# Contexts turned in squares of 32 on VectorE, scores from four row tiles of TensorE

### What does this kernel compute?

```python
Q = jnp.einsum('btx,dx->btd', text, Wq) + bq
K = jnp.einsum('bpx,dx->bpd', features, Wk) + bk
scores = jnp.einsum('btd,bpd->btp', Q, K) * scale
attn = jax.nn.softmax(scores, axis=-1)
attended = jnp.einsum('btp,bpd->btd', attn, features)
```

### Which lines change?

VectorE turns the contexts from SBUF to SBUF in squares of 32x32, in eight blocks per pair and sample pieces of 12 x 2 x 32 numbers per partition. What stands in a partition group of 32 after the turn belongs to 32 of the 125 partitions of context rows, so a score is now four matmuls with 32 rows of contraction, each into a bank of its own (three of 384 columns, one of 348), for each of 16 groups of 32 numbers and two samples. The queries are copied by ScalarE to each of the four partition groups (16 copies of 32x512). The maximum and the exponentials go over banks 0 to 2 and bank 3. TensorE's turns, the copies from PSUM and GpSimd's query copies go away; the tail works in bank 4 instead of 7, and the probabilities are turned into banks 5, 6 and 4.

```diff
 # sizes: QD = 4; QR = P // QD; LAST = SP - (QD - 1) * QR; CH = 2 * KD; PIECE = SJ * 2 * QR
+        qr = mq[:, :, :].rearrange("p k (c n) -> p k c n", c=QD)
+        turned = [(work[:, PIECE * n:PIECE * (n + 1)] if n < 6 else hsh[:, PIECE * (n - 6):PIECE * (n - 5)])
+                  .rearrange("p (j y i) -> p j y i", j=SJ, y=2) for n in range(8)]
...
 # ScalarE
-            def f_evac(pair, e):
...
+            def spread(pair, g, p, c):
+                for r in range(QD):
+                    ins = act.activation(qr[QR * r:QR * (r + 1), :, c, :].unsqueeze(1),
+                                         qT[QR * c:QR * (c + 1), g, :, p * P:(p + 1) * P], ACT.Copy)
+                    ins.then_inc(s["qr_ready"], 1)
...
 # attention on ScalarE
+                    tile_xT(pair - 1)
+                    tile_exp(pair - 1)
                     tile_hwT(pair - 1)
+                act.wait_ge(s["neg_bias"], pair + 1)
+                act.activation(probs[:, :, (QD - 1) * QR:SP], PS4[:, QD - 1, 0:SJ * LAST]..., ACT.Exp, ...)
+                act.activation(probs[:, :, 0:(QD - 1) * QR]..., PS4[:, 0:QD - 1, 0:SJ * QR]..., ACT.Exp, ...)
...
                 if not last:
+                    for c in range(QD):
+                        spread(pair + 1, g, p, c)
...
 # TensorE
+            def score(pair, m):
+                pe.wait_ge(s["block_turned"], 2 * (CH * pair + m + 1))
+                if m % 2 == 0:
+                    pe.wait_ge(s["qr_ready"], QD * (QD * pair + m // 2 + 1))
+                for y in range(2):
+                    for a in range(2):
+                        rows = slice(R * a, R * a + R)
+                        for r in range(QD):
+                            lanes = slice(QR * r, QR * (r + 1))
+                            n = QR if r < QD - 1 else LAST
+                            ins = mm(bank[r][rows, 0:SJ * n], qr[lanes, 2 * (m % 2) + y, m // 2, rows],
+                                     turned[2 * (m % 4) + a][lanes, :, y, 0:n], m + y == 0, m + y == CH)
                 ins.then_inc(s["s_done"], 1)
...
 # tile_base: the turn of the weighted rows (tile_hw) now stands between its second and third matmul
+                for m in range(CH):
+                    score(pair, m)
                     if not first:
+                        if m == 2:
                             tile_turn(pair - 1)
+                        if m == 4:
                             tile_gates(pair - 1)
                 if not first:
                     tile_base(pair - 1)
                     tile_low_rank(pair - 1)
+                pe.wait_ge(s["exp_done"], 2 * pair + 2)
...
 # VectorE
+            def block_turn(pair, p, m):
+                dve.wait_ge(s["s_done"], CH * pair + m + 1)
+                for a in range(2):
+                    lines = slot[2 * p + a].rearrange("p j (y n) -> p j y n", y=KD)[:, :, 2 * (m % 2):2 * (m % 2) + 2, QR * (m // 2):QR * (m // 2) + QR]
+                    dve.transpose(turned[2 * (m % 4) + a], lines).then_inc(s["block_turned"], 1)
...
                 if not first:
                     tile_norm(pair - 1)
+                for m in range(4, CH):
+                    block_turn(pair, p, m)
+                    if not first and m == 6:
+                        tile_logits(pair - 1)
+                if not first:
+                    tile_weights(pair - 1)
+                    tile_products(pair - 1)
+                dve.wait_ge(s["s_done"], CH * (pair + 1) + 4)
+                at.step(dve.tensor_reduce(gmax[:, 0:1], PS4[:, 0:QD - 1, 0:SJ * QR], AX.XY, ALU.max))
+                at.step(dve.tensor_reduce(gmax[:, 1:2], bank[QD - 1][:, 0:SJ * LAST], AX.X, ALU.max))
...
                 if not first:
                     tile_add(pair - 1)
+                if loads is not None:
+                    for a in range(2):
+                        dve.wait_ge(cslot_loaded[2 * (1 - p) + a], loads * 64)
+                    for m in range(4):
+                        block_turn(pair + 1, 1 - p, m)
+                dve.wait_ge(s["exp_done"], 2 * pair + 2)
```

More of the change, by code:

```diff
@@ L49, in bass_xattn_ffn_layers @@
     GW = 4 * SP
+    QD = 4
+    QR = P // QD
+    LAST = SP - (QD - 1) * QR
+    CH = 2 * KD
+    PIECE = SJ * 2 * QR
     R = 64
@@ L71, in sem @@
             return ctx.enter_context(nc.semaphore(name))
-        PS = [ctx.enter_context(nc.psum_tensor(f"bank{i}", [P, 512], F32)) for i in range(3, 8)]
-        PS3 = ctx.enter_context(nc.psum_tensor("banks012", [P, 3, 512], F32))
-        bank = [PS3[:, 0, :], PS3[:, 1, :], PS3[:, 2, :]] + [t[:, :] for t in PS]
+        PS = [ctx.enter_context(nc.psum_tensor(f"bank{i}", [P, 512], F32)) for i in range(4, 8)]
+        PS4 = ctx.enter_context(nc.psum_tensor("banks0123", [P, QD, 512], F32))
+        bank = [PS4[:, r, :] for r in range(QD)] + [t[:, :] for t in PS]
         xnat = sb("xnat", [P, T, D])
@@ L94, in bass_xattn_ffn_layers @@
         b12_bc = work[:, 3072:7168].rearrange("p (e n) -> p e n", e=E)
[L95 to L99, removed]
+        last_norm = work[:, 4608:5120]
+        last_xT = work[:, 5120:5632].rearrange("p (k n) -> p k n", k=KD)
+        last_gl = work[:, 5632:5632 + P + E1 + 1]
+        last_hw = work[:, 5769:5897]
+        last_hwT = work[:, 5897:6025]
         base_bc = work[:, 6656:7168]
-        FT = work[:, 0:4 * 2 * GW].rearrange("p (s a n) -> p s a n", s=4, a=2)
         blocks_of = normed[:, :, :].rearrange("p t d -> p (t d)")
@@ L118, in bass_xattn_ffn_layers @@
         b12rows = hsh[0:ES, 640:640 + 2 * P].rearrange("e (m n) -> e m n", m=2)
-        qring = spare[:, 0:2 * KD * P].rearrange("p (s k n) -> p s k n", s=2, k=KD)
-        probs = spare[:, 1024:1024 + S]
+        probs = spare[:, 1024:1024 + SJ * P].rearrange("p (j n) -> p j n", j=SJ)
         probsT = spare[:, 2560:2560 + SJ * P].rearrange("p (j n) -> p j n", j=SJ)
         mq = sb("mq", [P, KD, D])
+        qr = mq[:, :, :].rearrange("p k (c n) -> p k c n", c=QD)
         wbT = sb("wbT", [P, KD, D])
@@ L207, in bass_xattn_ffn_layers @@
         HG = P + E1 + 1
-        gmax = am[:, 5:8]
+        gmax = am[:, 5:7]
         STEPS = KD * SG
@@ L228, in bass_xattn_ffn_layers @@
             gateT_evac y_added h_done silu_done hT_ready y_done dve_ln dve_conv dve_rt dve_at dve_fin
-            pool_bias experts_done o_half q_done q_evac q_ring qbk_done qbk_ready ft_done ft_act ft_dve
+            pool_bias experts_done o_half q_done q_evac qr_ready qbk_done qbk_ready block_turned
             s_done neg_bias exp_done pt_done pt_evac o_done o_added gl_done gl_copied exp9 w_ready hw_ready
@@ L424, in _ @@
                                             bass.IndirectOffsetOnAxis(y_row[:, c, t:t + 1], 0)).then_inc(gathered[t], 16)
-            def q_copy(g, p):
-                pool.wait_ge(s["o_done"], 2 * g + p + 1)
-                pool.tensor_copy(qring[:, p].unsqueeze(1), qT[:, bass.ds(g, 1), :, p * P:(p + 1) * P]).then_inc(s["q_ring"], 1)
             def base_bias(t):
@@ L435, in _ @@
             pool.wait_ge(s["bias_loaded"], 16)
[L436 to L442, removed]
+            with pool.Fori(0, T - 2) as i:
+                base_bias(i)
             for t in (T - 2, T - 1):
@@ L654, in _ @@
             pair_q(3)
-            def f_evac(pair, e):
-                act.wait_ge(s["ft_done"], pair * 2 * STEPS + 2 * e + 1)
-                act.wait_ge(s["s_done"], pair * STEPS + e + 1)
-                act.activation(FT[:, e % 4, 0, :], bank[3 + 2 * (e % 2)][:, 0:GW], ACT.Copy).then_inc(s["ft_act"], 1)
+            def spread(pair, g, p, c):
[3 more added lines that the diff above has]
+                    ins.then_inc(s["qr_ready"], 1)
             def tile_root(t):
@@ L667, in tile_xT @@
                 act.wait_ge(s["last_turned"], t + 1)
-                act.activation(last_xT, bank[7].rearrange("p (k n) -> p k n", k=KD), ACT.Copy).then_inc(s["last_xT_evac"], 1)
+                act.activation(last_xT, bank[TAIL_BANK].rearrange("p (k n) -> p k n", k=KD), ACT.Copy).then_inc(s["last_xT_evac"], 1)
             def tile_exp(t):
@@ L676, in tile_hwT, with attention @@
                 act.activation(last_hwT, bank[6][:, 0:P], ACT.Copy).then_inc(s["hwT_evac"], 1)
-            def attention(pair, last=False, first=False):
+            def attention(pair, g, p, last=False, first=False):
                 if not first:
                     tile_root(pair - 1)
[L681 to L688, removed]
-                    tile_hwT(pair - 1)
-                if not last:
[L691 to L709, removed]
+                    tile_xT(pair - 1)
+                    tile_exp(pair - 1)
+                    tile_hwT(pair - 1)
+                act.wait_ge(s["neg_bias"], pair + 1)
+                act.activation(probs[:, :, (QD - 1) * QR:SP], PS4[:, QD - 1, 0:SJ * LAST].rearrange("p (j i) -> p j i", j=SJ), ACT.Exp,
+                               bias=am[:, 2:3], scale=SCALE, accum_out=am[:, 7:8]).then_inc(s["exp_done"], 1)
@@ new lines, in attention @@
```

(110 more changed lines are left out.)

### What did one profiled run look like?

One profiled execution on the slowest core, in us unless ns is written; L12 is line 12 of the kernel. 1 busy time (PEld: TensorE's weight loads), 2 busy tenths in 40 slices (PEclk: granted clock), 3 DMA queues, 4 the chain that ended last, 5 costly groups with the idle time before them and its releaser, 6 DMA issues.

```text
span 927.8 us, 18094 instructions
## 1 busy us (share of the span) xinstructions
PE 810.3 (87%) x6231; PEld 532.6 (57%) x6231; DVE 546.8 (59%) x1419; ACT 433.6 (47%) x803; POOL 94.0 (10%) x95
## 2 busy tenths in 40 slices
PE   3389879898888587988999897989999999999996
PEld 2378768788888454854444366545454554545442
DVE  2859978999999779363555564424252442524332
ACT  3368768888888435203555122332343322332341
POOL 1020110010010100011220410000000000000000
PEclk9799999999999879599999998999999999999998
DMA  9967999988682099401442589537557392938000
GB/s 207 195 170 187 220 201 209 197 187 208 150 212 49 3 306 327 161 30 51 144 145 99 159 220 237 144 85 181 140 127 180 86 224 73 232 84 231 11 11 11
DMA packets 68008, 141.32 MB, mean 152 GB/s; under 512 B 9423, under 2 KB 27519, under 8 KB 63704
## 3 DMA queue, kind: packets, MB, share of 16 engines
q1 hardware_dynamic: 64920, 130.73, 58.5%
q0 software_dynamic: 3040, 9.96, 3.7%
HBM read 130.97 MB, written 9.70 MB: 152 GB/s over the span
## 4 chain that ended last, share of the span: by engine, by line
PE 57%; DVE 15%; ACT 11%; issue 9%; DMA 7%; SPq 0%; ACTq 0%; POOL 0%; DVEq 0%; POOLq 0%; PEldq 0%
PE bank L720 21%; PE banks L720 15%; PE bank L1079 9%; ACT hsh L478 5%; DMA slots<-in_ctx_dram 5%; PE bank L750 3%; ACT slots L465 2%; DVE wbT L1250 2%; DVE st L1365 2%; DVE mq L1250 2%; PE banks L742 2%; PE bank L974 1%; DMA cw_bc<-in_L_xattn_bn_beta_dram 1%; PE bank L1143 1%; ACT mq L470 1%
## 5 line engine op out<-in xcount | busy, mean ns | idle before, releaser
L1079 PEld LDWEIGHTS bank<-ident,slots 125*128 125x128 f32 x768 | 81.4, 141 | 56.6 <-ACT work L660 28.5
L465 ACT ACTIVATE slots<-banks 128x500 f32<-128x500 f32 x144 | 84.3, 593 | 52.8 <-PE banks L742 45.4
L742 PE MATMUL banks<-ident,slots 125*128 125x125 f32 x576 | 87.0, 278 | 16.4 <-DMA slots<-in_ctx_dram 16.4
L478 ACT ACTIVATE hsh<-slots,wbT 128x1500 bf16<-128x1500 f32 x64 | 99.1, 1548 | 0.0
L1708 DVE COPY work<-bank 128x500 f32<-128x500 f32 x96 | 64.4, 677 | 58.5 <-PE bank L1079 55.0
L1079 PE MATMUL bank<-ident,slots 125*128 125x125 f32 x768 | 97.4, 275 | 1.4 <-PEq L1158 1.1
L720 PE MATMUL banks<-work,xnT 128*64 128x500 f32 x384 | 96.0, 599 | 0.0
L750 PE MATMUL bank<-identb,mq 128*128 128x128 bf16 x1152 | 81.7, 222 | 12.6 <-DVE mq L1250 11.5
L660 ACT ACTIVATE work<-bank 128x500 f32<-128x500 f32 x96 | 54.8, 587 | 72.9 <-PE bank L1079 72.9
L720 PE MATMUL bank<-slots,xnT 125*64 125x512 f32 x384 | 84.2, 594 | 0.0
L750 PE MATMUL bank<-identb,wbT 128*128 128x128 bf16 x1152 | 81.0, 221 | 0.7 <-DVE wbT L1250 0.5
(11 more groups left out here) (329 smaller groups left out, 1270.6 us busy)
## 6 DMA issues: line engine op xcount, KB each, us to landing
slots<-in_ctx_dram SPq DMA_DIRECT2D x32, 1344.0 KB
slots<-in_ctx_dram SPq DMA_DIRECT2D x15, 2688.0 KB
slots<-in_L_ffn_ew_dram SPq DMA_DIRECT2D x48, 256.0 KB, 4.9
ys_rows<-xnT SPq DMA_DIRECT2D x22, 256.0 KB, 2.6
slots<-in_ctx_dram SPq DMA_DIRECT2D x32, 156.0 KB
slots<-in_ctx_dram SPq DMA_DIRECT2D x15, 312.0 KB
slots<-in_ctx_dram SPq DMA_DIRECT2D x3, 896.0 KB
work<-in_L_ffn_eb_dram SPq DMA_DIRECT2D x2, 1024.0 KB, 11.5
```

What stands on the lines that cost most here:

```text
L465: act.activation(ctxT[p][:, g // SG, (g % SG) * GW:(g % SG + 1) * GW], bank[m % 4][:, 0:GW], ACT.Copy).then_inc(s["tp_evac"], 1)
L478: act.activation(signs, ctxT[p][:, k, :], ACT.Sign, bias=edge[p][:, k:k + 1], scale=1.0, accum_out=past_edge[p][:, k:k + 1]).then_inc(s["p ...
L742: ins = pe.transpose(bank[m % 4][:, q * SP:(q + 1) * SP], slot[p][0:SP, 4 * (g % SG) + q, (g // SG) * P:(g // SG + 1) * P], ident[0:SP, 0:SP])
L1079: ins = pe.transpose(bank[3 + 2 * (e % 2) + a][:, q * SP:(q + 1) * SP], slot[2 * p + a][0:SP, 4 * g + q, k * P:(k + 1) * P], ident[0:SP, 0 ...
```

### How long did it take before?

| what | value |
|---|---|
| time, median of 3 runs | 932.5 us (925.89 to 933.03) |
| profiled execution | 929.62 us, span 927.8 us |
| TensorE matmul busy | 810.3 us (87%), 6231 instructions |
| VectorE busy | 546.8 us (59%) |
| ScalarE busy | 433.6 us (47%) |
| GpSimd busy | 94.0 us (10%) |
| turns of the contexts (L1079) | 768 matmuls, 97.4 us |
| scores (L720, banks from work and xnT) | 384 records, 96.0 us |
| output product (L720, bank from slots and xnT) | 384 records, 84.2 us |
| copies of the turned contexts | VectorE 96 of 677 ns, ScalarE 96 of 587 ns |
| from 760 to 800 us of the span | TensorE busy 38.93 of 40 us, VectorE 15.67, ScalarE 11.74, DMA share 0.59, granted clock 1.00 |

### What was predicted before the run?

TensorE was taken to bound the kernel where the change acts. TensorE's 6 us gain, with 1 us charged for mostly hidden waits and copies, was netted to 5.75 us per pair, times eight 46 us: 932.5 - 46 = 886 us, range 850 to 930.

### Did it help?

The kernel now needs 7.5% less time.

The changed kernel takes 861.34 us (median of 4 runs, 860.12 to 863.01) against 932.61 us before: a ratio of 0.9253, 95% interval 0.9208 to 0.9297. That is 71 us less, where 46 us had been forecast. The profiled execution took 861.75 us with a span of 859.9 us.

A forecast was written before the change was run, and what follows sets the result against it.

The forecast's parts named there:

- TensorE bounds the kernel: Where the change acts, one pair of contexts takes 41.75 us, with the chain of waits on TensorE for nearly all of it.
- 11.5 us of turns per pair: TensorE's context turns, which the change removes; scores and turns together came to about 23 us per pair.
- 17 us of scores: Scores on TensorE per pair after the change, as 256 loads and matmuls; TensorE then gains 6 us.
- the 10.7 us that the prediction had worked out: Scores per pair, 16 groups, if all eight 32x64 tiles overlapped as the two column halves did before; doubted.
- The 70 ns per load and matmul: Densest stream in the trace, 81.0/1152; for 256 loads and matmuls of scores about 18 us.
- the way to the other side: Four row tiles do not overlap: scores 43 us per pair, time about 1090 us; slower by over 1% had chance 0.15.
- VectorE's turns fit: VectorE copies 16 pieces of 768 elements at an estimated 0.82 us, 13 us per pair, replacing 12 copies; final scores may wait.
- 1 us charged for waits and query copies: Charge for waits and ScalarE's query copies, mostly hidden behind the output product.
- A gain in eight pairs: The net gain of 5.75 us per pair was multiplied by eight, giving 46 us.
- the context loads still fit, barely: Context loads were said to fit a shorter pair, barely; no time was charged for them.

### Why was the prediction right, and where a term was off?

The time came out inside the forecast range of 850 to 930 us and faster, as forecast. The gain was 71 us where 46 us had been said. The main cause is that TensorE's turns of the contexts are gone from an engine that was full, while the scores in small matmuls took no longer than before.

- **That TensorE bounds the kernel, and that taking 11.5 us of turns per pair off it is the gain: right, and the main cause.** Before, a pair took 41.75 us from output product to output product, nearly all of it on TensorE; after, 30.5 us where no load is late. With the 96 transposes per pair put back on TensorE and their results unread, all else as changed, six of seven distances were 40.8 to 41.2 us again and TensorE was busy for 40.00 of 40 us. The kernel then took 935.3 us, in which a disturbance of about 13 us in one pair is half offset by an earlier start.
- **That 256 loads and matmuls per pair can hardly be issued so fast, hence 17 us of scores: wrong, and this is the term that was mis-sized.** The scores take 10.8 us (a block of 32 records in 1.35 us), the 10.7 us that the prediction had worked out for eight overlapping tiles and then put aside. The 70 ns per load and matmul was read from a stream of full-width bfloat16 matmuls and taken as the limit of issue. It was no such limit: with half the columns in each score matmul a load and its matmul came every 23 ns, and the time fell from 4.12 to 2.20 us for 96 records. At 17 us in place of 10.8 us the error is 6.2 us per pair, about 50 us in eight.
- **That all eight tiles overlap was the right condition for 10.7 us.** With the same number of records and columns, but all on the first 32 partitions, a block took 5.4 us at full granted clock, four times as much, and about 11 us at the half clock that most of the scores got; the kernel took 1472.6 us. The prediction had named this as the way to the other side, row tiles that do not overlap, with 1090 us; the missing part is the clock. The Trainium skill, TensorEngine Tiling (Array Packing), Key Properties, says that tiles work independently and can load weights and multiply in parallel; the 1.35 us agree. The order of the matmuls mattered little: with the row tile as the outermost loop 96 records took 4.61 us in place of 4.12 us, and the seven distances 222.9 us in place of 218.5 us.
- **That VectorE's turns fit: they do, but just.** A piece of 768 numbers takes 942 ns instead of the estimated 820 ns, 15 us per pair. The chain after the change lies on VectorE from the end of an output product to the end of the maximum, 16.6 us, as long as TensorE's work beside it.
- **1 us charged for waits and query copies: about right for a pair without a late load.** TensorE's turns and scores fell by about 12.2 us per pair (23 to 10.8), the distance by 11.3 us. The sum as written had subtracted only a quarter of that 1 us, a slip.
- **A gain in eight pairs: it is seven distances and a start.** The last distance before was only 37.0 us, since no next pair is turned in it, and the first output product moved from 611.9 to 613.5 us. The distances fell by 69.5 us in all.
- **That the context loads still fit, barely: nearly.** With one of six context rows loaded the distances after the first evened out at 30.3 to 30.6 us, and the sum of all seven fell by 4 us.

The two largest errors point opposite ways: the scores were charged about 50 us too much, and the 12.2 us of work per pair over eight pairs, 98 us, became 69.5 us, because there are only seven distances and because of waits, late loads and the last distance, which was short before. With 10.8 us for the scores the same sum would have come to about 836 us, 25 us too low and outside the range. That the time lay inside it is in part luck.

### What carries over to other kernels?

Where TensorE is full and other engines have slack, moving a layout change off it can be worth nearly its whole duration: here 11.3 us per pair for 11.5 us of turns. A product cut into small pieces need not cost more if the pieces fill all tiles of the array: here 10.8 us per pair against about 11.4 us before. A rate read from a dense stream of other matmuls is not yet a limit of issue: here 70 ns per load and matmul stood against 23 ns. After such a move, look at the engine that received the work: here VectorE's serial order ends up as long as TensorE's work beside it, and halving the columns of the scores made the distances between output products no shorter, so the next gain probably has to come from that order.

### What did the runs show of the hardware that was not expected?

- With all scores in one row tile of 32, the granted clock fell to 0.50 (1.2 GHz) in the scores, though the profile shows TensorE busy all the time, and was back at 1.00 (2.4 GHz) in the output product. It was still 1.00 in the first 2 us of scores and 0.57 from 800 to 825 us. Small matmuls on one row tile cost eight times as much here, 11 us per block in place of 1.35 us: four times by the tiles, twice by the clock.
- Float32 records of 32 rows and 192 or 168 columns, each a load and a matmul, came every 23 ns over eight tiles (96 in 2.20 us).
- With eight records of one row tile in a row, the first two records of the fourth row tile began within 0.13 us of the first of all, though 24 records stood ahead of them in the stream.
- With 768 more matmuls on TensorE one pair of the profiled execution took 13 us longer than the others, with two gaps of 3.84 and 3.64 us in which TensorE issued nothing and waited for nothing shown; the cause is open.
